# Attention with routed experts on one core: splits on GpSimd, a query block on VectorE, value products ahead of score products

**Profile.** How to read it: one execution, slowest core, us unless ns; L and a number is a source line. 1 busy time by engine, 2 the same in 40 slices (tenths; PEclk the granted TensorE clock), 3 DMA queues, 4 the chain that set the end, 5 groups by cost and what they waited for, 6 DMA issues and landing times.

```text
span 153.7 us, 4056 instructions
## 1 busy us (share of the span) xinstructions
PE 140.8 (92%) x1208; PEld 133.8 (87%) x1208; DVE 102.1 (66%) x314; ACT 78.0 (51%) x212; POOL 83.8 (55%) x102
## 2 busy tenths in 40 slices
PE   5986996889999999988889979999999999999991
PEld 5975885679989999987788879999999999999991
DVE  0547599969899996888785886437545354467441
ACT  3179356596556496850156324363675543634131
POOL 3566004297734678210876067777777777776000
PEclk9999999999999999999999999999999999999999
DMA  4999999421000001226957615987869876931353
GB/s 130 348 321 290 256 130 61 87 71 69 2 0 2 4 0 45 95 68 168 305 198 212 219 33 137 337 293 238 217 109 394 264 268 178 249 112 38 98 192 136
DMA packets 20013, 24.50 MB, mean 159 GB/s; under 512 B 3085, under 2 KB 11625, under 8 KB 19993
## 3 DMA queue, kind: packets, MB, share of 16 engines
q1 hardware_dynamic: 17952, 20.57, 48.8%
q0 software_dynamic: 1440, 2.82, 6.3%
q10 hardware_dynamic: 601, 0.87, 1.6%
HBM read 19.91 MB, written 4.33 MB: 158 GB/s over the span
## 4 chain that ended last, share of the span: by engine, by line
PE 76%; DVE 11%; ACT 6%; issue 2%; DVEq 1%; POOL 0%; POOLq 0%; ACTq 0%
PE psum L1395 23%; PE psum L1408 13%; PE psum L1457 9%; PE psum L1439 5%; PE psum L1170 3%; PE psum L1172 3%; PE psum L1171 3%; PE psum L1204 3%; PE psum L1422 2%; PE psum L1187 2%; ACT g_room L650 2%; PE psum L1303 1%; DVE perm L929 1%; PE psum L1380 1%; PE psum L1534 1%
## 5 line engine op out<-in xcount | busy, mean ns | idle before, releaser
L1395 PE MATMUL psum<-probT,w 128*128 128x128 f32 x368 | 45.3, 276 | 0.3 <-ACT probT L734 0.3
L1395 PEld LDWEIGHTS psum<-probT,w 128*128 128x128 f32 x368 | 43.0, 192 | 0.5 <-ACT probT L734 0.5
L745 ACT ACTIVATE prob<-psum,bias_col 128x128 f32<-128x128 f32 x92 | 26.2, 368 | 33.5 <-PE psum L1395 29.6
L1104 DVE SCALAR_TENSOR_TENSOR probT<-psum,bias_col,prob 128x128 f32<-128x128 f32 x92 | 26.0, 344 | 22.5 <-ACT prob L745 22.2
L580 POOL DMA_INDIRECT g_room<-xf_scratch,idx x22 | 22.1, 1003 | 17.6 <-DVE idx L1034 5.9
L536 POOL TENSOR_TENSOR prob<-prob,rowsum 128x1232 f32<-128x1232 f32 x8 | 18.0, 2250 | 16.6 <-DVE rowsum L842 16.6
L1408 PE MATMUL psum<-w,probT 128*128 x184 | 24.6, 278 | 1.6 <-DVE probT L1104 1.6
L1408 PEld LDWEIGHTS psum<-w,probT 128*128 128x128 f32 x184 | 22.5, 192 | 2.0 <-issue 1.9
L1457 PE MATMUL psum<-vo,probT 128*128 128x128 f32 (+1 forms) x160 | 19.3, 276 | 0.0
L589 POOL DMA_INDIRECT y_scratch<-xnT,out_row x16 | 16.1, 1007 | 5.7 <-issue 3.7
L1457 PEld LDWEIGHTS psum<-vo,probT 128*128 128x128 f32 (+1 forms) x160 | 18.5, 192 | 0.0
(11 more groups left out here) (182 smaller groups left out, 201.5 us busy)
## 6 DMA issues: line engine op xcount, KB each, us to landing
w<-in_L_ffn_W_dram SPq DMA_DIRECT2D x54, 256.0 KB, 5.4
early<-in_L_xattn_W_kv_dram SPq DMA_DIRECT2D x2, 512.0 KB, 6.0
y_scratch<-zero_rows SPq DMA_DIRECT2D x2, 512.0 KB, 10.2
x_sb<-in_x_dram SPq DMA_DIRECT2D x2, 256.0 KB, 4.7
early<-in_L_xattn_W_q_dram SPq DMA_DIRECT2D x1, 512.0 KB, 5.9
early<-in_L_xattn_W_out_dram SPq DMA_DIRECT2D x1, 512.0 KB, 8.3
early<-in_L_ffn_b_dram SPq DMA_DIRECT2D x1, 512.0 KB, 3.5
xf_scratch<-xf SPq DMA_DIRECT2D x2, 256.0 KB, 2.2
```

Of the source, the lines that this page charges most:

```text
L745: act.activation(silu[:, j % 2, c, :], psum[:, 2 * (j % 2), c * P:(c + 1) * P], ACT.Silu, bias=bias_col[:, 0, bass.ds(expert, 1), c]).then ...
L1104: dve.scalar_tensor_tensor(out=hT[:, j % 2, c, :], in0=psum[:, 2 * (j % 2) + 1, c * P:(c + 1) * P], scalar=bias_col[:, 1, bass.ds(expert[j ...
L1395: ins = pe.matmul(psum[:, 2 * (j % 2) + a, c * P:(c + 1) * P], w13[:, j % WR, a, c * P:(c + 1) * P], xt[:, j % XR, :], start=True, stop=True)
```

**Starting point.**

| what | value |
|---|---|
| median of three runs | 155.68 us |
| the profiled execution | 155.46 us, its span 153.7 us |
| TensorE (PE) busy | 140.8 us, 92% |
| VectorE (DVE) busy | 102.1 us, 66% |
| ScalarE (ACT) busy | 78.0 us, 51% |
| GpSimd (POOL) busy | 83.8 us, 55% |
| chain that ended last | PE 76%, DVE 11%, ACT 6% |
| granted TensorE clock | full in all 40 slices |

**Task.**

```python
xn = layernorm(x) * gamma + beta
q = split_heads(xn @ W_q) * 64 ** -0.5
k, v = split_heads of each half of ctx @ W_kv
attn = softmax(q @ k.T)                      # per batch and head, 512 x 77
x = x + merge_heads(attn @ v) @ W_out
xf = layernorm(x)
probs = softmax(xf @ Wg + bg); top two, renormalised to w
for e in range(8):                           # only the two chosen have weight
    h = silu(xf @ W1[e] + b1[e]) * (xf @ W3[e] + b3[e])
    y += w[e] * (h @ W2[e] + b2[e])
out = x + y
```

**Patch.** ScalarE no longer writes the rounded copy `xn_hi` of token tiles 0 to 3, and VectorE no longer subtracts to get `xn_lo`: GpSimd does both. The second block of transposed W_q is copied out of PSUM by VectorE. In `plan` the W_q blocks come ahead of `vecs` and the first token tile. The layernorm statistics of the second batch move on VectorE behind the g copies. On TensorE the value products are moved ahead of score products 0, 1 and 2, with other banks (vT 1 and 2 in banks 3 and 4, voT 4 and 5 in banks 0 and 1), and three instead of two groups of `vo` come ahead of score product 3. The exponentials of tiles 0 to 2 get other places in ScalarE's order.

```diff
@@ -309,17 +309,16 @@
         def bank_heads(bank, g):
             return bank[:, 0:len(g) * B * M].rearrange("p (b n) -> p b n", b=B)
 
-        plan = [("ctxT", 0)] + [("kT", i) for i in range(len(kv_groups))] + [("vecs", 0), ("xnT", 0)]
-        plan += [("wqT", i) for i in range(PAIRS // 4)]
-
+        plan = [("ctxT", 0)] + [("kT", i) for i in range(len(kv_groups))]
+        plan += [("wqT", i) for i in range(PAIRS // 4)] + [("vecs", 0), ("xnT", 0)]
         plan += [("g", i) for i in range(len(h_groups))] + [("xnT", 1)]
         xn_tiles = [range(0, 1), range(1, TB), range(TB, T)]
-        emptied_by = {"ctxT": "a", "vecs": "a", "wqT": "a", "kT": "a", "g": "ad", "xnT": "a"}
+        emptied_by = {key: "ad" if key[0] == "g" else "d" if key == ("wqT", 1) else "a" for key in plan}
         PB = 8
 
         def empties(n, who):
 
-            return sum(who in emptied_by[k] for k, _ in plan[:n + 1])
+            return sum(who in emptied_by[key] for key in plan[:n + 1])
 
         place = {key: n for n, key in enumerate(plan)}
 
@@ -335,7 +334,7 @@
         Y_OWN = {T - 3: 3, T - 2: 4}
         vo_groups = [(b, range(i, min(i + 4, CH))) for b in range(B) for i in range(0, CH, 4)]
         stage = [("vT", i) for i in range(len(kv_groups))] + [("voT", i) for i in range(len(h_groups))]
-        EARLY_VO = 2
+        EARLY_VO = 3
         stage += [("vo", i) for i in range(EARLY_VO)] + [("xnT", 2)] + [("vo", i) for i in range(EARLY_VO, len(vo_groups))]
         pt_groups = [range(i, min(i + 4, CH)) for i in range(0, CH, 4)]
         for t in [*range(TB), *range(TB, T, 2)]:
@@ -344,7 +343,7 @@
             stage += [("y", k) for k in pair if k not in Y_OWN]
         slot = {key: n for n, key in enumerate(stage)}
 
-        OWN = {("voT", 4): 3, ("voT", 5): 4}
+        OWN = {("vT", 1): 3, ("vT", 2): 4, ("voT", 4): 0, ("voT", 5): 1}
         LATE = {("pT", TB, 0): 7, ("pT", TB, 1): 6, ("pT", TB, 2): 2, ("pT", TB + 1, 0): 4, ("pT", TB + 1, 1): 5, ("pT", TB + 1, 2): 0,
                 ("y", TB): 7, ("pT", TB + 2, 0): 6, ("pT", TB + 2, 1): 2, ("pT", TB + 2, 2): 0,
                 ("pT", TB + 3, 0): 7, ("pT", TB + 3, 1): 6, ("pT", TB + 3, 2): 2, ("y", TB + 3): 0}
@@ -511,11 +510,23 @@
                 pool.wait_ge(ln_pool, 2 * n + 1)
                 pool.tensor_tensor(rstd[:, tiles], rstd[:, tiles], neg_half[:, tiles], ALU.pow).then_inc(ln_pool, 1)
 
-            for n in range(TWICE):
-                rstd_step(n)
-                if n == 0:
-                    other_constants()
-
+            def split_xnT(n):
+
+                tiles = slice(xn_tiles[n].start, xn_tiles[n].stop)
+                if n < 2:
+                    pool.wait_ge(pre_act, empties(place[("xnT", n)], "a"))
+                else:
+                    pool.wait_ge(st_free, slot[("xnT", 2)] + 1)
+                pool.tensor_scalar(xn_hi[:, tiles, :], xnT[:, tiles, :], 1.0, 1.0, ALU.mult, ALU.mult).then_inc(xn_split, 1)
+                pool.wait_ge(xn_split, n + 1)
+                pool.tensor_tensor(xn_lo[:, tiles, :], xnT[:, tiles, :], xn_hi[:, tiles, :].bitcast(F32),
+                                   ALU.subtract).then_inc(xn_ok[n], 1)
+
+            rstd_step(0)
+            other_constants()
+            for n in range(2):
+                split_xnT(n)
+            rstd_step(1)
             pool.wait_ge(ln_pool, 2 * TWICE)
             pool.wait_ge(ln_out, TB)
             for t in halves[1]:
@@ -538,13 +549,7 @@
                                    rowsum[:, t, :].rearrange("p (h o) -> p h o", o=1).broadcast_to([P, H, M]),
                                    ALU.mult).then_inc(s_norm, 1)
                 if t == 0:
-
-                    later = slice(TB, T)
-                    pool.wait_ge(st_free, slot[("xnT", 2)] + 1)
-                    pool.tensor_scalar(xn_hi[:, later, :], xnT[:, later, :], 1.0, 1.0, ALU.mult, ALU.mult).then_inc(xn_split, 1)
-                    pool.wait_ge(xn_split, 1)
-                    pool.tensor_tensor(xn_lo[:, later, :], xnT[:, later, :], xn_hi[:, later, :].bitcast(F32),
-                                       ALU.subtract).then_inc(xn_ok[2], 1)
+                    split_xnT(2)
                 elif t == 2:
                     pool.wait_ge(st_free, slot[("vo", len(vo_groups) - 1)] + 1)
                     pool.iota(iota_n.rearrange("p (b t q) -> p b t q", b=B, t=TB), pattern=[[BANK, B], [1, TB], [TB, P]],
@@ -622,13 +627,13 @@
             def empty_xnT(n, bank):
 
                 tiles = slice(xn_tiles[n].start, xn_tiles[n].stop)
-                for dst in (xn_hi, xnT) if n < 2 else (xnT,):
-                    ins = act.activation(dst[:, tiles, :], bank[:, 0:len(xn_tiles[n]) * P].rearrange("p (a d) -> p a d", d=P),
-                                         ACT.Identity, scale=gamma_sb, bias=beta_sb)
-                return ins
+                return act.activation(xnT[:, tiles, :], bank[:, 0:len(xn_tiles[n]) * P].rearrange("p (a d) -> p a d", d=P),
+                                      ACT.Identity, scale=gamma_sb, bias=beta_sb)
 
 
             for n, (kind, i) in enumerate(plan):
+                if "a" not in emptied_by[(kind, i)]:
+                    continue
                 bank = psum[:, n % PB, :]
                 act.wait_ge(pre_mm, n + 1)
                 if kind == "ctxT":
@@ -643,7 +648,7 @@
                                          bank[:, 0:len(g) * B * M].rearrange("p (a m) -> p a m", a=len(g)), ACT.Copy)
                 elif kind == "xnT":
                     if i == 0:
-                        act.wait_ge(pre_act, place[("vecs", 0)] + 1)
+                        act.wait_ge(pre_act, empties(place[("vecs", 0)], "a"))
                     ins = empty_xnT(i, bank)
                 else:
                     par, g = h_groups[i]
@@ -676,11 +681,11 @@
             for i, g in enumerate(kv_groups):
                 empty_stage(("vT", i), vT[:, g.start:g.stop, :],
                             stage_bank(("vT", i))[:, 0:len(g) * B * M].rearrange("p (a m) -> p a m", a=len(g)))
-            exps(0)
             for i, (par, g) in enumerate(h_groups):
                 act.wait_ge(st_mm, slot[("voT", i)] + 1)
                 act.activation(head_cols(voT, par, g), bank_heads(stage_bank(("voT", i)), g), ACT.Copy).then_inc(st_free, 1)
-            exps(1)
+                if i == 1:
+                    exps(0)
 
             def empty_chunks(key, g, dst):
 
@@ -691,9 +696,9 @@
                 act.wait_ge(st_mm, slot[("vo", i)] + 1)
                 empty_chunks(("vo", i), g, vo[:, b])
                 if i == EARLY_VO - 1:
+                    exps(1)
                     act.wait_ge(st_mm, slot[("xnT", 2)] + 1)
                     empty_xnT(2, stage_bank(("xnT", 2))).then_inc(st_free, 1)
-            exps(2)
 
             def empty_pT(t):
 
@@ -704,6 +709,8 @@
                     elif i == 0 and t >= 2:
                         act.wait_ge(st_mm, slot[("y", t - 2)] + 1)
                     empty_chunks(("pT", t, i), g, probT[:, t % 2])
+                    if t == 0 and i == 1:
+                        exps(2)
 
             def empty_y(t):
                 empty_stage(("y", t), y_out[:, t, :], stage_bank(("y", t))[:, 0:P])
@@ -815,16 +822,15 @@
             dve.wait_ge(ld["x0"], 16)
             ln_stats(x_sb, halves[0])
             ln_apply(0, x_sb, xn)
-            dve.wait_ge(ld["x1"], 16)
-            ln_stats(x_sb, halves[1])
             for n, (kind, i) in enumerate(plan):
                 if kind == "g":
                     copy_bank(n, kind, i)
-                elif kind == "xnT":
-                    tiles = slice(xn_tiles[i].start, xn_tiles[i].stop)
-                    dve.wait_ge(pre_act, empties(n, "a"))
-                    dve.tensor_tensor(xn_lo[:, tiles, :], xnT[:, tiles, :], xn_hi[:, tiles, :].bitcast(F32),
-                                      ALU.subtract).then_inc(xn_ok[i], 1)
+                elif (kind, i) == ("wqT", 1):
+                    dve.wait_ge(pre_mm, n + 1)
+                    dve.tensor_copy(wqT[:, 4 * i:4 * i + 4, :],
+                                    psum[:, n % PB, :].rearrange("p (a d) -> p a d", d=P)).then_inc(pre_dve, 1)
+            dve.wait_ge(ld["x1"], 16)
+            ln_stats(x_sb, halves[1])
 
             def scores(t):
                 return psum[:, 3 * (t % 2):3 * (t % 2) + 3, :].rearrange("p a n -> p (a n)")[:, 0:HM].rearrange("p (h m) -> p h m", h=H)
@@ -1175,7 +1181,7 @@
 
                 if n >= PB:
                     for who, s in (("a", pre_act), ("d", pre_dve)):
-                        if who in emptied_by[plan[n - PB][0]]:
+                        if who in emptied_by[plan[n - PB]]:
                             pe.wait_ge(s, empties(n - PB, who))
                 return psum[:, n % PB, :]
 
@@ -1207,7 +1213,9 @@
             for n, (kind, i) in enumerate(plan):
                 if kind == "g":
                     par, g = h_groups[i]
-                    pe.wait_ge(pre_act, empties(place[("wqT", (g.stop - 1) // 4)], "a"))
```

(25 more changed lines are left out.)

**Predicted.** The prediction took TensorE and VectorE in turn as the limit; an opening about 0.8 us earlier, less delays given back around score product 2, summed to about 0.5 us of gain: 155.1 us, range 154.2 to 156.0.

**Effect.** The edit saved 0.75% of the run time.

The changed kernel takes 154.82 us (median of 11 runs, 154.49 to 156.09) against 156.07 us of the kernel before beside it (11 runs, 155.60 to 157.13): ratio 0.9925, with a 95% interval of 0.9899 to 0.9951, so 0.75% faster. In a second session the changed kernel took 154.97 us against 156.21, ratio 0.9901 (0.9863 to 0.9939). The profiled execution has a span of 152.9 us against 153.7.

The account below looks back on a forecast made before the run.

Parts of the forecast that it names:

- The earlier start: First score product starts about 0.8 us earlier through work taken from ScalarE; tile 0's scores reach VectorE near 16.7 us.
- The price at score product 2: Waiting for six value-output copies, it starts near 23.2 us instead of 21.4; VectorE's maximum of tile 2 near 25.2.
- routing starts from both: At the stretch's end routing needs VectorE, level to 0.5 us early, and TensorE, up to 0.8 early; gain about 0.5 us.
- joint limit: Where the change acts, TensorE and VectorE take turns as the limit; VectorE is nearly always busy from 17.5 us.
- TensorE's lead: TensorE, freed of the wait for value-output copies, starts score product 4 about 0.8 us earlier.
- its three waits: VectorE's waits for TensorE at tiles 5 to 7, 0.38, 0.24 and 0.25 us, close because VectorE is 0.4 us late.
- The expert stage passes it on unchanged: The expert stage behind routing, bound by TensorE, passes on the gain of about 0.5 us unchanged.
- The way to a slower kernel: Score product 2's wait and late exponentials leave VectorE 0.9 us behind, TensorE's lead unused: about 156.3 us; slower, chance 0.12.

**Why the prediction was right, with a size too small.**

The main cause: TensorE waits 1.1 us less before it starts on the probabilities (3.1 us of waits between 8 and 34 us instead of 4.2), and from there to the ranks it works without a gap, so that lead arrives whole at the end: 1.09 us at the first transposes of probabilities, 1.04 us at the ranks, counted from ScalarE's first copy of keys. Timed, the kernel went from 156.07 to 154.82 us, ratio 0.9925 (0.9899 to 0.9951). I had forecast 155.1 us from 155.68, a gain of about 0.5 us, and the gain is twice that. That 155.1 is only 0.3 us off owes something to luck: the kernel before took 0.4 us more beside the changed one than in the runs that I forecast from.

**The earlier start, right in time, half wrong in cause.** I expected TensorE's g products and the scores of tile 0 some 0.8 us earlier, by work taken from ScalarE: the rounded copy of a tile and the second query block. Counted from the first copy of keys, the g products did start 0.77 us earlier (10.58 - 7.33 against 10.04 - 7.56) and the maximum of tile 0 came 0.71 us earlier (17.48 - 7.33 against 17.00 - 7.56). But the two reliefs do not add up. With the query blocks first and the second one copied by VectorE, and the second batch's statistics moved behind g, but nothing else changed, the transposes of probabilities started 0.78 us earlier. On top of that the splits gave nothing: put back alone, 23.76 against 23.77 us, and with score product 3 moved ahead of `vo` 23.03 against 23.01. Without the query copy they gave 0.35 us (24.18 against 24.53), since TensorE's wait ahead of the g products fell from 0.69 to 0.34 us. Once the query blocks are first that wait is gone, and ScalarE itself waits 0.51 us for the g products; with the splits back it waits 0.16 us. That the statistics' place does nothing by itself is argued, not shown: in the kernel before they end at 9.46 us, ahead of the g products.

**The price at score product 2, right in size, wrong in meaning.** I expected that product at 23.2 us, the maximum of tile 2 at 25.2 and the row sum of tile 2 at 34.1. They stood at 23.20, 25.21 and 34.23. So close a match is partly luck, since this execution's first copy of keys is 0.23 us later than that of the kernel before; counted from it the product is 1.57 us later than before, the maximum not at all, the row sum 0.31. And I counted these as given back. TensorE has by then done value-output products that it did after score product 2 before, and its 1.2 us wait behind those is gone. Taken together the new order is a gain: alone it brought 0.33 us, undone alone it cost 0.32.

**The step that gave the small size: "routing starts from both".** I made VectorE a joint limit of the stretch from 34 to 61 us, expected it level to 0.5 us early at its end, and let that halve TensorE's lead of 0.8 us. Two things were wrong. First, VectorE was no limit. It was busy without a wait from tile 4 to tile 7, but what TensorE needed from it was ready in time. With 0.80 us more work on VectorE the ranks came at 54.65 us against 54.64; with 1.44 us more, its maximum of tile 7 came 1.30 us later and TensorE stood still for 0.43 us, so the slack is 0.87 us; with eight more transposes on TensorE, 0.72 us, the ranks came 0.74 us later. So the gain is TensorE's lead undivided. The trace of the kernel before already hinted at it: VectorE waited for TensorE three times there, and TensorE for nobody between 34 and 64 us. Second, VectorE came further ahead than forecast: its maximum of tile 7 stood at 49.87 us instead of 50.56. I had put its three waits at their idle times, 0.38 + 0.24 + 0.25 = 0.87 us; with them gone, the way from the maximum of tile 4 to that of tile 7 fell from 15.23 us (35.33 to 50.56) to 13.99 (35.88 to 49.87), by 1.24. Of that, 0.18 us is that a maximum reads 1.38 us where VectorE did not wait for it and 1.44 where it did. The start of that way in the kernel before:

```profile
35.33 1.38 DVE L846 TENSOR_REDUCE negmax<-psum 128x16 f32<-128x1232 f32 x1
```

**"The expert stage passes it on unchanged": right.** From the ranks to the end of the span both profiles have 90.7 us. The gain at the ranks is 1.04 us, that of the medians 1.25 us, with an interval of 0.8 to 1.6 us (0.49% to 1.01% of 156.07).

**The way to a slower kernel did not come about.** It needed VectorE 0.9 us behind at the end. VectorE was 0.5 us behind at tile 2 (34.23 against 33.69) and ahead at tile 7 (49.87 against 50.56), since its three waits for TensorE closed, as forecast.

The wait of 1.29 us that the change made ahead of score product 2 was worth taking away: with score product 3 ahead of `vo` and the last value outputs in other banks the kernel took 154.13 us, ratio 0.9870 (0.9835 to 0.9905), and the lead at the ranks grew by another 0.76 us.

The page "Perfetto Trace Analysis" of the Trainium skill, section "Optimization Strategies" under the DMA part, advises: "When the matmul engine is idle waiting for other engines to finish their work, optimize those engines that are blocking the critical path to keep the matmul engine going." This case's traces agree and narrow it: ScalarE ended all of TensorE's waits listed for the kernels before and after, yet what work taken from it is worth depends on the wait that is left. The splits gave 0.35 us while TensorE still waited for the query blocks, and nothing once it did not.

**What to carry to other kernels.**

When an engine is busy without a gap, that does not make it a limit: ask who waits for it, and add some work to it to measure its slack. Add up the waits of the engine that does set the end, up to the point from which it runs without a gap; the difference of these sums was the whole gain here (4.2 - 3.1 = 1.1 us). A wait that goes can be worth more than the idle time that the profile lists for it (1.24 us for three of 0.87 us in sum). Relief for an engine counts only where it isn't about to wait anyway, so two reliefs ahead of one wait need not add up; undo each with and without the other. And where the order of products leaves a long wait, another product that is ready belongs into it.

**What the runs showed of the hardware.**

The start of a kernel varies by as much as the change is worth: ScalarE's first copy of keys, behind loads, constants and transposes of the context, started from 7.33 to 8.44 us in the fourteen profiled executions. Counted from it, two executions of the same kernel agreed to 0.01 us at 31 and at 62 us, and five executions of kernels that are alike up to there had the first transposes of probabilities at 23.74 to 23.78 us. So in this case a difference of 0.3 us can be read from one trace each, where medians of six to twelve runs, with intervals of 0.2% to 0.4% to either side, cannot tell it.

GpSimd needs 1.01 us for the remainders of 128x384 elements in the kernel after, where VectorE took 0.56 us before:

```profile
15.35 0.56 DVE L826 TENSOR_TENSOR xn_lo<-xnT,xn_hi 128x384 fp32r<-128x384 f32 x1
```

```profile
14.90 1.01 POOL L522 TENSOR_TENSOR xn_lo<-xnT,xn_hi 128x384 fp32r<-128x384 f32 x1
```

The page "GPSIMD Engine Reference" of the Trainium skill, section "Engine selection", has GpSimd about twice as slow for elementwise operations with two inputs; the trace agrees with a factor of 1.8. It cost nothing, since the remainders were done at 15.91 us and the scores of tile 1 started at 18.41.
